# Side-work tables of its own for the last scan batch, and a half of the down projection placed inside it

**Profile.** The page is one execution under the profiler, slowest core; times in us unless marked ns, Lnnn a source line. Parts: engine busy times, 40 slices in busy tenths (PEclk is TensorE's granted clock), DMA queues, the critical chain, the costliest instruction groups (busy, mean ns, idle before and its releaser), DMA issues. The chain is left out here.

```text
span 596.9 us, 7983 instructions
## 1 busy us (share of the span) xinstructions
PE 467.4 (78%) x1962; PEld 316.4 (53%) x1962; DVE 405.4 (68%) x537; ACT 269.4 (45%) x426; POOL 298.4 (50%) x260
## 2 busy tenths in 40 slices
PE   5882447738989499767797999899999999999500
PEld 1310012415546355554465788788888888888400
DVE  0799879998999998997986567634444444444243
ACT  4548527736676647345663443422232322232104
POOL 0266979936969459763593150033333333333435
PEclk9565666769969889879898999999999999999955
DMA  8999999987989869987957845267776777765463
GB/s 322 273 284 280 304 302 283 287 276 208 289 248 257 273 182 269 301 251 234 297 151 276 332 143 164 84 156 170 171 183 165 166 160 179 164 164 141 48 277 141
DMA packets 89115, 132.12 MB, mean 221 GB/s; under 512 B 13536, under 2 KB 44896, under 8 KB 87776
## 3 DMA queue, kind: packets, MB, share of 16 engines
q1 hardware_dynamic: 81920, 122.27, 69.4%
q0 software_dynamic: 7152, 9.34, 8.5%
HBM read 104.68 MB, written 30.45 MB: 226 GB/s over the span
## 5 line engine op out<-in xcount | busy, mean ns | idle before, releaser
L1282 POOL TENSOR_TENSOR hc<-h,cc 128x512 f32<-128x512 f32 x128 | 161.1, 1275 | 96.4 <-DVE h L930 92.2
L930 DVE TENSOR_TENSOR_SCAN h<-bank,wide_dx 128x512 f32<-128x512 f32 x128 | 150.3, 1210 | 13.3 <-ACT bank L804 10.3
L648 PE MATMUL bank<-w,xbT 128*128 x468 | 117.4, 400 | 1.5 <-DVE ab L1145 0.9
L804 ACT ACTIVATE bank<-wide_delta,aneg 128x512 f32<-128x512 f32 x120 | 80.2, 687 | 39.9 <-DVE h L930 38.5
L648 PEld LDWEIGHTS bank<-w,xbT 128*128 128x128 f32 x468 | 85.1, 188 | 18.5 <-issue 2.0
L1305 POOL DMA_INDIRECT acc_rows<-ob,lst x20 | 31.2, 1560 | 89.2 <-ACT ob L872 85.1
L913 DVE TENSOR_TENSOR wide_dx<-wide_dx,bank 128x2048 f32<-128x2048 f32 x31 | 70.5, 2274 | 6.8 <-DMA wide_dx<-delta_rows 6.6
L669 PE MATMUL bank<-w,aT 128*128 x312 | 73.3, 379 | 0.0
L1150 DVE TENSOR_TENSOR ab<-bank,sg 128x512 f32<-128x512 f32 x35 | 24.2, 692 | 64.6 <-PE bank L648 60.5
L669 PEld LDWEIGHTS bank<-w,aT 128*128 128x128 f32 x312 | 58.7, 189 | 9.2 <-issue 0.2
L578 PE MATMUL bank<-wd,act 128*128 128x256 f32 x256 | 63.4, 403 | 0.2 <-DVE act L1012 0.2
(11 more groups left out here) (146 smaller groups left out, 546.3 us busy)
## 6 DMA issues: line engine op xcount, KB each, us to landing
wide_dx<-delta_rows SPq DMA_DIRECT2D x124, 256.0 KB, 6.0
wide_delta<-delta_rows SPq DMA_DIRECT2D x120, 256.0 KB, 6.0
act_quarters<-ab SPq DMA_DIRECT2D x35, 256.0 KB, 3.0
abp<-act_quarters SPq DMA_DIRECT2D x35, 256.0 KB, 2.8
w<-in_w SPq DMA_DIRECT2D x6, 1024.0 KB, 7.8
xb<-slots SPq DMA_DIRECT2D x39, 128.0 KB, 2.3
w_raw<-in_w SPq DMA_DIRECT2D x8, 512.0 KB, 5.2
odd_rows<-in_empty SPq DMA_DIRECT2D x1, 2176.0 KB, 18.6
```

The costliest lines, as they stand in the source:

```text
L648: mm = nc.tensor.matmul(dst[i % 2][:, :], xbT[:, i % 2, x, k, :], w1_flat[:, ds(base + ((w * DT + k) * 2 + half) * INTER, INTER)], start=( ...
L804: act_(decay, delta, ACT.Exp, scale=aneg[:, n:n + 1]).then_inc(decay_ready, 1)
L930: nc.vector.tensor_tensor_scan(out=h[:, n % 4, :], data0=da[(NG * b + n) % 3][:, :], data1=wide[1][(NG * b + n) // 4 % RING][:, n % 4, :], ...
L1282: po.tensor_tensor(out=hc[:, n % 8, :], in0=h[:, n % 4, :], in1=cc[:, b % 2, :], op=ALU.mult).then_inc(hc_ready, 1)
```

**Starting point.**

| what | value |
|---|---|
| median of 3 runs | 595.84 us (595.04 to 599.01) |
| the profiled execution: its time, its span | 598.71 us, 596.9 us |
| PE (TensorE) busy | 467.4 us, 78% of the span |
| DVE (VectorE) busy | 405.4 us, 68% |
| ACT (ScalarE) busy | 269.4 us, 45% |
| POOL (GpSimd) busy | 298.4 us, 50% |
| 238.6 to 319.3 us (last scan batch) | DVE 73.53, PE 60.55, POOL 54.32 of 80.70 us, PE clock 0.89 |
| 319.3 to 336.1 us | PE 16.11 of 16.80 us, PE clock 0.90 |
| 336.1 to 374.0 us (shared expert of the last batch) | PE 37.51 of 37.90 us, PE clock 1.00 |
| 374.0 to 596.0 us (experts, final norm) | PE 185.73 of 222.00 us, PE clock 0.93 |

**Computes.**

```python
x = x + ssm_scan(x)                     # h = A_bar*h + Bx, y = sum_n h*C, + x*D; 4 batches of 512 rows, 256 channels, 16 states
x = layernorm(x)
logits = x @ router_w                   # 8 experts, the best 2 of each row, softmax over the two
routed = sum_k score_k * (silu(g) * u) @ w2[expert_k]      # g, u = split(x @ w1[expert_k])
shared = (silu(x @ w_gate) * (x @ w_up)) @ w_down          # 1024 wide
out = layernorm(x + routed + shared)
```

**Modification.** The last batch gets tables of its own (TENSOR_L, SCALAR_L, VECTOR_L, POOL_L), since nothing has to be prepared there for a following batch. In them the down projection of the second batch starts at group 1 instead of 5 and is done by group 6 instead of 12; the routing and gates of the third batch stand one to three groups earlier; and four pieces of the third batch's own down projection (`own.down0.0` to `own.down0.3`) stand at groups 28 to 31, where the tables before had `down0.0` alone, at group 31. AFTER loses `down0.1` to `down0.3` of the third batch. The amount of work is the same.

```diff
+TENSOR_L = {1: ["down0.1"], 2: ["down0.2"], 3: ["down0.3"], 4: ["turn0", "turn1"], 5: ["down1.0", "down1.1"],
+            6: ["down1.2", "down1.3"], 9: ["back0", "back1"], 10: ["logits", "g0"], 11: ["tokens", "g1"], 12: ["u0"],
+            13: ["u1"], 14: ["ranks"], 16: ["g2"], 17: ["g3"], 18: ["u2"], 19: ["u3"], 20: ["g4"], 21: ["g5"],
+            22: ["u4"], 23: ["u5"], 24: ["g6"], 25: ["g7"], 26: ["u6"], 27: ["u7"], 28: ["own.down0.0"],
+            29: ["own.down0.1"], 30: ["own.down0.2"], 31: ["own.down0.3"]}
+SCALAR_L = {8: ["turn0", "turn1"], 10: ["back0", "back1"], 12: ["logits"], 13: ["twin"], 15: ["g0", "g1"], 17: ["ex"],
+            20: ["g2", "g3"], 24: ["g4", "g5"], 28: ["g6", "g7"]}
+VECTOR_L = {4: ["down0"], 5: ["turn0", "turn1"], 9: ["down1"], 10: ["back0", "back1"], 13: ["tokens", "first"],
+            14: ["second"], 16: ["u0"], 17: ["ranks", "u1"], 20: ["ex", "rows"], 21: ["u2"], 22: ["u3"], 25: ["u4"],
+            26: ["u5"], 29: ["u6"], 30: ["u7"]}
+POOL_L = {5: ["rstd"], 16: ["tok"], 21: ["score", "rows", "scatter0"], 22: ["scatter1"], 23: ["scatter2"],
+          24: ["scatter3"], 25: ["scatter4"], 26: ["scatter5"], 27: ["scatter6"], 28: ["scatter7"]}
+TENSOR_SIDE, SCALAR_SIDE = (TENSOR_0, TENSOR_AT, TENSOR_L), (SCALAR_0, SCALAR_AT, SCALAR_L)
+VECTOR_SIDE, POOL_SIDE = ({}, VECTOR_AT, VECTOR_L), (POOL_0, POOL_AT, POOL_L)
...
-    for name in tables[min(b, 1)].get(n, ()):
+    for name in tables[0 if b == 0 else 2 if b == LAST else 1].get(n, ()):
         m = b + (1 if name in PREP_STEPS else -2 if name in LATE else -1)
+        name = name.removeprefix("own.")
...
-AFTER = ([(REST, "down0.1"), (LAST, "quad"), (REST, "down0.2"), (REST, "down0.3"), (LAST, "turn0"), (LAST, "turn1")]
-         + [(REST, f"down1.{k}") for k in range(3)]
-         + [(LAST, "back0"), (LAST, "back1"), (REST, "down1.3"), (LAST, "logits"), (LAST, "g0"), (LAST, "tokens"),
-            (LAST, "u0"), (LAST, "g1"), (LAST, "u1"), (LAST, "ranks")]
+AFTER = ([(LAST, n) for n in ("quad", "turn0", "turn1")] + [(REST, f"down1.{k}") for k in range(3)]
+         + [(LAST, "back0"), (LAST, "back1"), (REST, "down1.3")]
+         + [(LAST, n) for n in ("logits", "g0", "tokens", "u0", "g1", "u1", "ranks")]
```

More of the change, by code:

```diff
@@ L138, in count_uses @@
         for n in range(NG):
-            for m, name in side_steps((TENSOR_0, TENSOR_AT), b, n):
+            for m, name in side_steps(TENSOR_SIDE, b, n):
                 name, _, piece = name.partition(".")
@@ L810, in _ @@
                         take_y(b, 0)
-                    for m, name in side_steps((SCALAR_0, SCALAR_AT), b, n):
+                    for m, name in side_steps(SCALAR_SIDE, b, n):
                         (prep if name in PREP_STEPS else post)(m, name)
@@ L1054, in _ @@
                     scan(b, n)
-                    for m, name in side_steps(({}, VECTOR_AT), b, n):
+                    for m, name in side_steps(VECTOR_SIDE, b, n):
                         post(m, name)
@@ L1290, in _ @@
                                          in1=wg_hi[:, side, k, :].bitcast(F32), op=ALU.subtract).then_inc(wg_ready, 1)
-                    for m, name in side_steps((POOL_0, POOL_AT), b, n):
+                    for m, name in side_steps(POOL_SIDE, b, n):
                         post(m, name)
```

**Effect.** The kernel now needs 1.2% less time.

The changed kernel took 589.07 us (median of 6 runs, 586.16 to 591.34) against 594.19 us for the kernel before on the same chip (6 runs, 590.92 to 599.01). The ratio on record is 0.9884, with a 95% interval of 0.9844 to 0.9923. In a second set, run later, it took 590.35 us (4 runs) against 595.85 us (10 runs), ratio 0.9870 (0.9801 to 0.9938). Some executions of a kernel are slower than its fastest by over 1.5%; all medians, run counts and ratios here leave these out. A ratio with its interval is not the plain quotient of the two medians beside it (0.9914 for the first pair), but that quotient lies inside each interval.

The account below looks back on a forecast made before the run. The prediction took VectorE, then GpSimd at the batch's end, to bound the changed stretch, with TensorE setting the end from there. Its terms, 3.5 + 3.3 = 6.8 us off, gave 589.0 us, range 585.5 to 593.5.

Parts of the forecast that it names:

- the first term: Between the last quad and the turn: down0.2 and down0.3 of the third batch leave, about 3.5 us off the chain.
- The second term: Last scan batch: GpSimd's last product ends about 3.3 us earlier, with one more product of 1.25 us in its stretch.
- The 3.45 us wait of VectorE: VectorE in the last batch: the second batch's down projection at groups 1 to 6 should end this wait.
- GpSimd's first scatter: Last batch: GpSimd's scatters start one group (about 1.1 us of scan) and 3.45 us earlier.
- The rival: Last batch: earlier gates hold the scan three times, 10.4 us less 3.5 saved, about 602.7 us; slower by over 1%: 0.04.

**Why the prediction came out right.**

The forecast was 589.0 us; 589.07 us were measured. That they agree to 0.1 us is luck in part. The 6.8 us that were forecast were taken off 595.84 us, the median of three runs of the kernel before; its six runs on the same chip have a median of 594.19 us, so by the medians 5.1 us came off. By the ratio it is 0.8 to 1.6%, so that it stays open whether the gain is over 1%. The forecast had two terms: 3.5 us from taking two pieces of the down projection out from between the last quad (TensorE's sum over the states of the last four groups) and the turn (TensorE's transposes of the fourth batch's result), and 3.3 us from a shorter last scan batch.

**The main cause of the measured gain is the first term.** In the kernel before, 16 matmuls of the third batch's down projection ran for 4.61 us on TensorE between the last quad and the turn, although TensorE had waited 3.06 us for GpSimd just ahead of that quad. With these two pieces put ahead of the quad, and nothing else changed, the kernel took 589.62 us against 594.64 us (ratio 0.9922, 0.9883 to 0.9960): as much as the whole change, within the intervals. With all new tables but the two pieces behind the quad it took 593.77 us against the same 594.64 us (ratio 0.9974, 0.9931 to 1.0016). In the traces, the time from GpSimd's last product to the turn fell from 6.25 us to 1.84 us. What follows the layer norm, from the transposes back to the first expert block, runs on TensorE nearly without a gap (41.03 of 41.70 us busy) and kept the gain: 41.76 us before and 41.72 us after.

**The step that was mis-sized is this term, by TensorE's clock, in both directions.** The prediction took the quad at its 1.83 us and priced no clock. The stretch to the turn gave 6.25 - 1.84 = 4.41 us instead of 3.5, as the quad took 1.06 us. But the stretch from the turn to the transposes back grew from 6.95 us to 7.86 and 7.69 us in two traces, so 3.5 and 3.7 us were left: this term came out at its size only because the two misses cancel. The granted clock of the changed kernel from the last product on (columns: stretch, length, busy time and instructions of PE, PEld, DVE, ACT, POOL, granted clock, DMA share, GB/s):

```profile
316.08:317.92 1.84, 1.07 (x9) 0.16 (x9) 1.84 (x2) 0.60 (x1) 0.00 (x1) 1.00 0.52 142
317.92:321.00 3.08, 3.08 (x12) 2.81 (x13) 2.35 (x10) 0.00 (x0) 0.00 (x0) 0.55 0.94 382
321.00:325.78 4.78, 4.78 (x23) 4.10 (x22) 2.88 (x3) 1.93 (x4) 1.87 (x5) 0.93 1.02 394
```

of the kernel before, over the quad:

```profile
319.30:321.10 1.80, 1.76 (x8) 0.16 (x9) 1.80 (x2) 0.00 (x0) 0.00 (x0) 0.56 0.52 132
```

and of the kernel in which only the two pieces were put ahead of the quad:

```profile
316.00:318.14 2.14, 1.42 (x11) 0.19 (x10) 2.14 (x2) 0.60 (x1) 0.00 (x1) 1.00 0.57 119
318.14:325.20 7.06, 6.41 (x32) 5.45 (x32) 4.55 (x12) 1.94 (x4) 1.86 (x5) 1.00 1.00 396
```

The quad runs at the full clock, 2.4 GHz, in the changed kernel and with the two pieces alone put ahead of it; in the kernel before its stretch was granted 0.56. In the changed kernel TensorE then falls to about the lower level, 1.2 GHz, for the turn and the first pieces after it (0.55 in this trace, 0.50 in the second): it had been idle 1.41 us ahead of the quad (1.36 in the second) and 0.72 us behind it. Where TensorE was busy right up to the quad, with the two pieces, the clock stays at 1.00 and the 24 matmuls behind the turn take 5.34 us instead of 6.36. The Trainium skill, "TensorE: Matmul & The Clock Gate", section "What's actually happening", says that the lower clock is the default and that activity lifts it. The two traces of the changed kernel agree, with 0.7 to 0.9 us lost behind the idle times. But nearly the same idle times cost nothing in another trace, of the changed kernel with VectorE reading the ranks two groups earlier:

```profile
312.94 1.06 PE L531 MATMUL bank<-hc,pack 128*32 128x512 f32 x8 [1.31 <-POOL hc L1298]
...
314.73 1.23 PE L543 MATMUL bank<-pack,rT 128*128 128x128 f32 x8 [0.72 <-ACT rT L789]
...
315.80 5.35 PE L594 MATMUL bank<-wd,act 128*128 128x256 f32 x24
```

There the clock stayed at 1.00, and the turn to the transposes back took 7.06 us. And the quad took 1.06 us behind 3.07 us of idle time in the trace with the second batch's down projection alone moved to the front, but 1.83 us behind 3.06 us in the kernel before. So what decides whether the clock falls stays open; its fall made the chain behind the quad 0.7 to 0.9 us longer in two traces of three.

**The second term held within the spread of its batch.** The 3.45 us wait of VectorE for the second batch's late down projection ended, as forecast; with that down projection alone moved to the front the batch shrank from 80.70 to 78.14 us. With all tables it took 78.88, 77.61 and 76.68 us in three traces (the last one of the kernel with the two pieces put back), so 1.8 to 4.0 us came off against 3.3 forecast. GpSimd's first scatter was forecast 4.55 us earlier in the batch, and came 3.1 and 4.3 us earlier in the two traces of the changed kernel. What the forecast did not price is a longer wait: gate g2 stands on TensorE one group before VectorE reads the ranks (each token's place among its expert's rows) out of the bank that g2 needs, so TensorE waits 6.00 us there instead of 3.48, and what follows in TensorE's order comes late: silus, a decay (1.11 us of VectorE's waiting), and the quads that GpSimd needs. With VectorE reading the ranks two groups earlier TensorE's waits there fell to 2.56 us, VectorE's ended, the batch took 76.47 us and the kernel 587.11 us against 594.64 us (ratio 0.9839, 0.9760 to 0.9919). Its interval overlaps that of the changed kernel, and the batch of 76.68 us came with a wait of 5.97 us, so the worth of this step is not shown.

**The rival, earlier gates that wait for their banks and hold the scan three times for 3.45 us each, came in kind but not in size:** gate g2 waited 2.52 us longer for its bank than before, but VectorE's own waits ahead of the batch's last scan were 0.95 us (in one trace of two) and 1.11 us.

**What stays open:** how much of the measured time the shorter batch is worth. From the batch's start to the end, the traces of the changed kernel are 6.0 and 7.0 us shorter than before, of which the first term is 3.5 and 3.7; the trace of the kernel with only the two pieces put ahead of the quad is 4.8 us shorter. The times of these two kernels do not resolve the difference: the start of the last batch alone lies between 235.1 and 239.0 us, even in two executions of the same program (238.59 and 235.66 us before).

**What to carry to other kernels.**

Look at what stands between two links of a chain in one engine's own order: work placed just behind a wait is paid in full, and the same work just ahead of it is nearly free (here 4.61 us of matmuls, of which 0.36 us stuck out of the wait). When a step moves earlier on one engine, look at the step that frees its buffer as well, or the wait may only move: here TensorE's wait at one gate grew from 3.48 to 6.00 us. And compare traces stage by stage from a common event, with more than one trace of each kernel: two executions of the kernel before differed by 2.9 us ahead of the changed stage and by 0.03 us in it, but two of the changed kernel by 1.27 us in it.

**What the hardware showed.**

Some small VectorE operations were stretched by GpSimd's products. These are operations on 128x32 elements of the changed kernel, with GpSimd's products, in rows of one timeline of all engines:

```profile
272.06 0.19 DVE L989 TENSOR_TENSOR eq<-lg,mx 128x32 f32<-128x32 f32 x1
272.15 1.26 POOL L1298 TENSOR_TENSOR hc<-h,cc 128x512 f32<-128x512 f32 x1 [2.18 <-DVE h L946]
272.28 1.18 DVE L991 TENSOR_TENSOR key<-eq,pack 128x32 f32<-128x32 f32 x1
273.50 0.19 DVE L992 TENSOR_REDUCE kk<-key 128x4 f32<-128x32 f32 x1
...
280.88 1.27 POOL L1298 TENSOR_TENSOR hc<-h,cc 128x512 f32<-128x512 f32 x1
...
281.35 0.19 DVE L1013 TENSOR_TENSOR rk<-bank,offs 128x32 f32<-128x32 f32 x1
...
331.97 0.19 DVE L991 TENSOR_TENSOR key<-eq,pack 128x32 f32<-128x32 f32 x1
```

The operation that started during the product ended at 273.46 us, 0.05 us after the product (273.41), and took 1.18 us, where the one just ahead, of the same size, took 0.19. The same operation for the next batch, with no product running (331.97 us), took 0.19 too. So did one that ran wholly inside a product but has one of its two inputs in PSUM (281.35 us). The Trainium skill, "SBUF — State Buffer", section "Who interferes with whom", says that a VectorE instruction with two SBUF inputs contends with a GpSimd instruction that reads SBUF, and that the lock is exclusive. By that rule the operation waits for the product's end, and the trace agrees, in the operation that is spared as well. Neither engine's row counts this as a wait: it is inside VectorE's busy time.
